# Fused transformer layer pair on one core: order of the FFN products, of two output products and of one value copy in the attention rounds

## The edit

F0 and F1 move from `AFTER` to step 16 of `BESIDE` (behind the transposes of tile 13, ahead of a part of the last AV product of head 1), in the banks of the finished score tiles (4 and 5). ScalarE's GELU of both therefore stands between its copies of tiles 13 and 14, and so does the first step of the FFN chain on VectorE (the statistics). The other three steps hang on K01, Q00 and Q01. H0 and H1 stand ahead of O0 and O1 (before: O0, H0, H1, O1). The banks of all of `AFTER` are dealt anew. In all eight rounds ScalarE's exponential of tile 7 stands behind its copies of V2 and Wo and of tile 4's transposes (before: ahead of them). The number and the sizes of the instructions stay.

```diff
-                  15: ["Wv", ("AV11", 0, 2)], 16: [("AV11", 2, 4)], 18: [("AV11", 4, 6), ("AV11", 6, 8)]}
+                  15: ["Wv", ("AV11", 0, 2)], 16: ["F0", "F1", ("AV11", 2, 4)], 18: [("AV11", 4, 6), ("AV11", 6, 8)]}
...
-                      "Wv", "AV11"]
-        TILE_BANKS = [0, 1, 0, 1, 0, 1, 0, 1, 1, 0, 0, 1, 4, 5, 0, 1]
+                      "Wv", "F0", "F1", "AV11"]
+        TILE_BANKS = [0, 1, 0, 1, 0, 1, 0, 1, 1, 0, 0, 1, 4, 5, 0, 4, 5, 1]
...
-        EXP_FIRST = (7,)
+        EXP_FIRST = ()
         SUMS_LAST = (3, 6)
-        AFTER = ["F0", "F1", "K01", "Q00", "K00", "Q01", "O2", "AV10", "O3", "O0", "H0", "H1", "O1", "FP"]
-
-        FFN_STEPS = {"Q00": 1, "O2": 2, "AV10": 3}
+        AFTER = ["K01", "Q00", "K00", "Q01", "O2", "AV10", "O3", "H0", "H1", "O0", "O1", "FP"]
+
+        FFN_STEPS = {"K01": 1, "Q00": 2, "Q01": 3}
...
-        BANKS = TILE_BANKS + [0, 2, 3, 1, 0, 2, 3, 1, 0, 2, 3, 1, 0, 2]
+        BANKS = TILE_BANKS + [4, 5, 2, 3, 0, 1, 2, 3, 0, 1, 2, 3]
...
                 for s in range(2 * NT - LAG, 2 * NT):
                     low_p(u, s)
-                    if r is last_round and s == 2 * NT - 1:
+                    if s == (2 * NT - 1 if r is last_round else 2 * NT - LAG):
                         ffn(u, r, 0)
                     low(finished(s + LAG, r), r)
...
                 r = attention_round(u)
                 heads(u, r)
-                ffn(u, r, 0)
                 for name in [x_ for x_ in AFTER if x_ in ROUND.read_by_dve]:
```

## What the kernel has to compute

```python
def _L0_attn_ref(x, W_K, W_Q, W_V, W_O):
    k = jnp.einsum('ihd,bpd->biph', W_K, x)
    q = jnp.einsum('ihd,bpd->biph', W_Q, x)
    v = jnp.einsum('ihd,bpd->biph', W_V, x)
    scores = jnp.einsum('biph,biqh->biqp', k, q)
    mask = jnp.tril(jnp.ones((pos, pos), dtype=x.dtype))
    masked = scores * mask - jnp.float32(10000000000.0) * (1.0 - mask)
    attn = jax.nn.softmax(masked / jnp.sqrt(jnp.float32(d_head)), axis=-1)
    z = jnp.einsum('biqp,biph->biqh', attn, v)
    z_flat = jnp.transpose(z, (0, 2, 1, 3)).reshape(b, pos, -1)
    return jnp.einsum('df,bqf->bqd', W_O, z_flat)

def bitlinear(x, w):                       # of _L0_ffn_ref
    x_hat = absmax_quant(layer_norm(x))    # clip(x * 128 / gamma, ...) * gamma / 128
    w_hat = ternarize_weights(w)
    return jnp.einsum('bsd,od->bso', x_hat, w_hat)
...
    h = bitlinear(x, w_fc)                 # 256 -> 1024
    h = jax.nn.gelu(h, approximate=False)
    return bitlinear(h, w_proj)            # 1024 -> 256
...
x = x + _L0_attn_ref(xn, ...) + _L0_ffn_ref(xn, ...)
```

## The kernel as it stood

| | |
|---|---|
| time, median of 3 runs | 716.67 us (716.0 to 716.7) |
| profiled execution: time / span | 717.07 us / 715.2 us |
| TensorE (PE) busy | 670.7 us, 94% |
| weight loads (PEld, beside PE) | 601.6 us, 84% |
| VectorE (DVE) busy | 524.7 us, 73% |
| ScalarE (ACT) busy | 379.6 us, 53% |
| GpSimd (POOL) busy | 197.4 us, 28% |
| chain that ended last | PE 77%, DVE 12%, ACT 5%, issue 3% |
| one round of the loop (240.00 to 306.33) | PE 64.74 of 66.33 us, granted clock 1.00 |

### One profiled run, no edit

One profiled execution on the slowest core, in us unless ns is written; L12 is line 12 of the kernel. 1 busy time (PEld: TensorE's weight loads), 2 busy tenths in 40 slices (PEclk: granted clock), 3 DMA queues, 4 the chain that ended last, 5 costly groups with the idle time before them and its releaser, 6 DMA issues.

```text
span 715.2 us, 13867 instructions
## 1 busy us (share of the span) xinstructions
PE 670.7 (94%) x4290; PEld 601.6 (84%) x4290; DVE 524.7 (73%) x1292; ACT 379.6 (53%) x832; POOL 197.4 (28%) x305
## 2 busy tenths in 40 slices
PE   3699999999999999999999999999999888999997
PEld 2488888889888988888898879888888867999996
DVE  5776778667876778776678667876767988676773
ACT  2555746573765467455737663774568664232322
POOL 2324202410331133023203410430143274142313
PEclk9789999999999999999999999999999989999999
DMA  8400200020001001000200010010014009757330
GB/s 292 162 1 16 64 1 0 15 62 0 15 22 40 0 15 57 5 0 15 62 0 0 22 55 0 15 33 0 1 49 122 15 1 210 137 163 124 52 66 17
DMA packets 40255, 34.50 MB, mean 48 GB/s; under 512 B 4995, under 2 KB 39075, under 8 KB 39971
## 3 DMA queue, kind: packets, MB, share of 16 engines
q1 hardware_dynamic: 40226, 34.15, 18.6%
HBM read 24.18 MB, written 9.96 MB: 48 GB/s over the span
## 4 chain that ended last, share of the span: by engine, by line
PE 77%; DVE 12%; ACT 5%; issue 3%; POOL 1%; DMA 0%; DVEq 0%; ACTq 0%
PE gp L1449 11%; PE gp L1451 11%; PE gp L1450 11%; PE tp L1455 8%; PE sc L1502 4%; PE sc L1499 4%; PE sc L1500 4%; PE sc L1786 4%; PE tp L1449 3%; PE tp L1451 2%; PE tp L1450 2%; PE tp L1571 2%; PE gp L1455 2%; DVE pT1l L1152 1%; PE gp L1561 1%
## 5 line engine op out<-in xcount | busy, mean ns | idle before, releaser
L702 POOL TENSOR_SCALAR prob<-prob,rinv 128x1024 f32<-128x1024 f32 (+7 forms) x128 | 96.0, 752 | 200.0 <-DVE rinv L1144 200.0
L865 ACT ACTIVATE prob<-sc,nmax 128x1024 f32<-128x1024 f32 (+7 forms) x128 | 95.7, 747 | 92.5 <-DVE nmax L1139 92.5
L1455 PE MATMUL tp<-ident,prob 128*128 128x128 f32 x576 | 85.0, 275 | 9.3 <-DVE pT1l L1152 8.9
L1139 DVE CUSTOM_DVE_ANT_1 sc<-sc,mask 128x1024 f32<-128x1024 f32 (+1 forms) x64 | 66.0, 1032 | 35.7 <-PE sc L1502 35.6
L1455 PEld LDWEIGHTS tp<-ident,prob 128*128 128x128 f32 x576 | 67.5, 140 | 22.7 <-DVE pT1l L1152 15.0
L1152 DVE TENSOR_TENSOR pT1l<-tp,pT1h 128x512 fp32r<-128x512 f32 (+3 forms) x128 | 69.2, 582 | 3.8 <-ACT pT1h L874 2.8
L874 ACT ACTIVATE pT1h<-tp 128x512 fp32r<-128x512 f32 (+3 forms) x128 | 59.6, 522 | 16.7 <-PE tp L1455 15.7
L1449 PE MATMUL gp<-pT1h,vh 128*128 128x512 f32 (+2 forms) x128 | 49.9, 390 | 1.9 <-DVE vl L1084 1.9
L1451 PE MATMUL gp<-pT1h,vl 128*128 128x512 f32 (+2 forms) x128 | 46.1, 360 | 0.0
L1450 PE MATMUL gp<-pT1l,vh 128*128 128x512 f32 (+2 forms) x128 | 45.9, 359 | 0.0
L874 ACT ACTIVATE pT0h<-tp 128x512 fp32r<-128x512 f32 (+1 forms) x64 | 26.5, 442 | 32.7 <-PE tp L1455 32.7
(11 more groups left out here) (518 smaller groups left out, 2069.1 us busy)
## 6 DMA issues: line engine op xcount, KB each, us to landing
qk_scratch<-stagh SPq DMA_DIRECT2D x16, 256.0 KB, 3.5
st_q<-qk_scratch SPq DMA_DIRECT2D x16, 192.0 KB, 5.1
st_k<-qk_scratch SPq DMA_DIRECT2D x16, 192.0 KB, 5.5
raw_q<-in_L_attn_W_Q_dram SPq DMA_DIRECT2D x8, 256.0 KB, 2.6
raw_k<-in_L_attn_W_K_dram SPq DMA_DIRECT2D x8, 256.0 KB, 2.7
raw_v<-in_L_attn_W_V_dram SPq DMA_DIRECT2D x8, 256.0 KB, 3.0
raw_q<-in_L_attn_W_O_dram SPq DMA_DIRECT2D x8, 256.0 KB, 2.5
qk_scratch<-stagl SPq DMA_DIRECT2D x8, 256.0 KB, 3.1
```

The costliest lines, as they stand in the source:

```text
L702: nc.gpsimd.tensor_scalar(prob[s % 4][:, 0:w], prob[s % 4][:, 0:w], rinv[:, s % 4:s % 4 + 1], 1.0, ALU.mult, ALU.mult).then_inc(pn_done, 1)
L865: nc.scalar.activation(prob_view(prob[s % 4], TILE[s]), score_view(sc[s % 2], TILE[s]), ACT.Exp, scale=-1.0, bias=nmax[:, s % 4:s % 4 + 1] ...
L1139: nc.vector.tensor_tensor_reduce(score_view(sc[s % 2], i), score_view(sc[s % 2], i), mask_view(i), -1.0, 3e38, ALU.add, ALU.min, nmax[:, s ...
L1455: last = nc.tensor.transpose(g[:, k * P:(k + 1) * P], b, idn)
```

## Forecast, written ahead of the run

TensorE was taken to bound the rounds; 1.9 us (value copy) plus 4.6 us (end of the round) made 6.5 us, 716.7 - 6.5 = 710.2, taken as 710.5 us, range 708.8 to 713.5.

## Measured

New time over old: 0.988, so faster.

The changed kernel takes 707.72 us (median of 4 runs, 707.43 to 708.33) against 716.4 us before (also a median of 4): a ratio of 0.988, 95% interval 0.9863 to 0.9898, or 8.7 us less.

A forecast was written before the change was run, and what follows sets the result against it.

The forecast's parts named there:

- the value copy: Value block, eight rounds: copying V2 before tile 7's exponential removes TensorE's wait for V2's low part, 1.9 us in total.
- the end of the round: H0 and H1 ahead of O0 remove the waits before O0 and FP: 0.66 us in each of seven rounds, 4.6 us.
- What bounds the rounds: All eight rounds: TensorE, busy 64.74 of 66.33 us, is the bound, its work unchanged, so only its waits count.
- The need for sooner hidden rows: Before the turns: they would start 1.7 us sooner, needing earlier hidden rows; the chain starts some 3 us sooner.
- The way to the other side: GELU, table load and statistics delay K00 or hidden rows 1.3 us in seven rounds, 9 us: 719 us; slower 0.04.
- allowance of 0.3 us for small new waits: Whole kernel: 710.5 us taken instead of 710.2, as small new waits may appear.

## Looking back

### Why the prediction missed its range: the value copy priced at half of its worth, the end of the round priced right

The main cause of the 8.7 us (716.4 to 707.7) is that TensorE, which bounds the eight rounds of layer 0, no longer waits at three places in a round for the low part of a copy, in a work list that is otherwise the same. Such a copy has two steps: ScalarE writes the high part of a result, then VectorE the low part, and the next product needs both. Two of the places lie at the end of each of seven rounds and are worth 0.67 us a round together (when this part was put in alone, 5.4 us by the time, with 4.4 to 6.4 as the interval, and 4.7 us by the length of the rounds). The third lies at the value block in all eight rounds and is worth about 0.5 us a round (4.2 us when put in alone, with 3.2 to 5.1 as the interval).

**What bounds the rounds.** The prediction took TensorE for the bound and counted only its waits. Right: the product behind the value block starts 0.50 us sooner, everything behind it keeps that lead, and the rounds shrank by about the sum of the parts (0.52 and 0.67 alone, 1.15 together).

**The value copy: this step failed, by its size.** The prediction priced it at 1.9 us, eight times the 0.24 us of TensorE's row of waits. With this copy moved ahead of tile 7's exponential, and nothing else changed, the kernel gained 4.2 us (ratio 0.9942, interval 0.9929 to 0.9956) and 0.52 us a round. The cause is in how the row counts. The matmuls overlap in the records: three 128-column transposes have a row of 0.49 us, but the product behind them starts 0.25 us after their first start when nothing holds it, and started 0.73 us after it in the kernel before. The idle bracket begins only where the modelled end of the transposes lies, so the first 0.24 us of the 0.48 us of waiting stood in the rows as TensorE's busy time. The waits at the end of the round were covered by busy rows in the same way: in the eight rounds together TensorE's busy time fell by 5.6 us with the same matmuls. The missed 0.26 us a round (0.50 us of lead against 0.24) are 2.1 us in eight rounds, and 6.5 + 2.1 = 8.6 is about the measured gain. The mechanism named (ScalarE sits idle while V2 is finished) was right: the copy went into that gap, the low part came 1.10 us sooner, where the prediction said most of a microsecond, and tile 7's later exponential gave TensorE no new wait.

**The end of the round: right, mechanism and size.** Here the prediction worked with distances between starts instead of the bracket: 0.25 us ahead of the output product O0, which waits for the copy of AV10's result, and 0.41 us ahead of the second FFN product FP, which waits for the copy of the turned hidden rows H1; 0.66 us a round. Alone, this part made the rounds 0.67 us shorter. With O0 put back ahead of the turns, and the FFN chain left early, O0 started 0.27 us and FP 0.42 us behind the matmul ahead of it, as before the change, and the kernel took 713.4 us, as long as with the value copy alone (713.3). So it is the products that now stand between AV10 and O0 (2.2 us), and between H1 and FP (2.9 us), that hide the two copies.

**The need for sooner hidden rows: right.** The prediction said that this order needs the rows earlier, and that the chain starts some 3 us earlier. Its first statistics start 47.2 us into the round instead of 51.5, 4.3 us earlier, and the rows are done 1.76 us ahead of their turn. With the order changed and F0, F1 left late, TensorE waited 10.1 us for the rows in seven rounds and the kernel took 720.0 us, slower than before. Moving F0 and F1 gains nothing directly; it pays by letting the turns go ahead.

**The way to the other side did not come.** The fear was that GELU with its table load (1.28 us on ScalarE) and the statistics, now ahead of the last probability copies, would hold up TensorE. The last of these copies and the low part of AV11 do come 1.4 us later in the round, but the latter is done at 352.60, 4 us before its reader O2 starts at 356.57. The prediction's allowance of 0.3 us for small new waits was not needed either: inside a round TensorE's only bracketed waits are the two for pT1l, 1.2 us, that were there before.

**The range.** Its lower end of 708.8 allowed the sum to fall short by 1.4 us only. The sum mixed two ways of pricing a wait, by distance of starts at the end of the round and by the bracket at the value block. At the end of the round the rows of the kernel before already showed a wait of 0.15 us ahead of O0 with no bracket at all, so the bracket was known to fall short, and the range should have reached down for it.

The Trainium skill (Perfetto Trace Analysis, Identifying the Most-Contended Engine) says that matmul busy time is no good measure of how near a kernel is to the roofline, since pipelined instructions look smaller in the trace than they are, and points to the busy share of the weight loads, beside the share of peak FLOPs. This case agrees that the weight loads are the steadier measure: in one round, with the same matmuls, TensorE's busy time fell from 64.90 to 64.13 us, that of the weight loads only from 57.89 to 57.74 us. The distortion of the matmul rows went the other way here, though: overlapping rows covered a part of the waits, so that TensorE looked busier than it was. The waits of the weight loads came nearer to the price as well. For the value block's low part they were 5.2 us in total before and 1.6 after, 3.6 us less, where the matmul row said 1.9 and the copy alone gave 4.2.

The profiled executions differ by 9.5 us in span, 0.8 us more than the medians. Behind the rounds the new kernel's stretch is 0.8 us shorter (143.3 against 144.1 us) though nothing was changed there; in the other four kernels it took 143.4 to 144.6 us, so it varies by as much with no change in it. Ahead of the rounds the first score product starts 1.3 us sooner, and 1.1 us of that are lost again at once: the granted clock was at the lower of its two levels (1.2 GHz, 0.50 in the rows) up to about 43 us instead of 42, and the next V products were 0.21 us apart instead of 0.12. What set the clock was not looked for.

### What to carry to other kernels

On an engine whose rows overlap, price a wait by the distance between starts against the same pair of instructions where nothing waits, and take the waits of the weight loads as a check (3.6 us here for a wait worth about 4). The idle bracket of a matmul was too small at all three places of this kernel, and behind short transposes it was half of the truth. A wait for a two-step copy (ScalarE, then VectorE) at the end of a dependent pair was hidden here by 2.2 and 2.9 us of independent products put between, but such a reordering is only worth doing once the input of what is pulled forward is early enough; here the one half without the other was worth nothing or cost 6.7 us. Before trusting that a small instruction can go first on a helping engine, see what the idle time ahead of it was waiting for: a finished product may have been standing behind it.

### What the runs showed that was not expected

At FP and at O0 the wait cost about 0.1 us beyond its own length: the first weight load after it starts with its matmul (304.33 for both at FP), and the second matmul comes 0.22 us behind instead of 0.12. In the undisturbed stream each weight load starts about 0.11 us ahead of its matmul (365.06 and 365.17 at FP's second matmul after the change). The prediction had counted these 0.20 of its 0.66 us a round. That the late weights are the reason is a reading of the rows, not tested, and a wait is not needed for it: behind the turns of H1, where nothing is waited for, O0's weight load starts at 362.12, its first matmul at 362.15 and its second 0.20 us later. So the 0.1 us is saved only where the product then follows another product of its kind, and at the value block, which stands behind transposes in both kernels, there was none to save (0.31 us before, 0.32 after).

The runs show no effect of the parts of this change on one another: by the length of the rounds 0.52 and 0.67 us alone make 1.19 against 1.15 together. By the time 4.2 and 5.4 us alone make 9.6 against 8.7, with intervals of about 1 us to either side of each.
